# Expert loops of a routed mixture in three products of float32r halves

### Which function is being tuned?

```
for e in range(E):                      # E = 16 experts
    g = h @ w_gate[e].T                 # 256 -> 176
    u = h @ w_up[e].T                   # 256 -> 176
    out = silu(g) * u @ w_down[e].T     # 176 -> 256
    y = y + cw[:, e:e+1] * out          # cw is zero but for the top 6 (layer 0) or top 4 (layer 1)
```

### Which lines change?

Both products of the expert loops are computed as three products of float32r halves. The transposed tiles are split as they leave PSUM: ScalarE writes the high half, VectorE the difference. The weights are split as well, in quarters of an expert (304 columns): ScalarE writes the high halves to a second array, which lies over buffers idle by then (rows to be sent, slabs, part of x), and VectorE puts the low halves over the float32 weights. Some quarters are split during the last slab steps, some in one burst between slabs and loop, the rest during the first fifteen steps of the loop. Every expert gets at least one tile, so that tile i needs experts 0 to i at most. Two of three key loads for the attention that follows move to later tiles, the third behind the loop, and some small work of the first loop moves to later tiles. Buffers are laid out anew.

```diff
+WALL = E * WEXP
+QUARTER = WEXP // 4
+QUARTERS = 4 * E
+EARLY_EXPERTS = 6
+BEFORE = 4 * EARLY_EXPERTS, 8
+BURST = 4, 12
...
+        experts = arena
+        experts_lo = arena[:].bitcast(F32R)
+        experts_hi = [at("experts_hi0", [P, WALL], L_AT - (NT - TPB) * D, F32R), at("experts_hi1", [P, WALL], L_AT, F32R)]
...
+        def split_by(layer, step):
+
+            first = BEFORE[layer] + BURST[layer]
+            return min(QUARTERS, first - (QUARTERS - first) * (step + 2) // -16)
...
@@ SyncE, first loop
                 load_rows(0, i)
-                if i in (XG, 2 * XG, 3 * XG):
-                    load_keys(i // XG - 1)
+                if i == 54:
+                    sp.wait_ge(ey_done, 48)
+                    load_keys(0)
+                if i == 78:
+                    sp.wait_ge(ey_done, 72)
+                    load_keys(1)
...
@@ ScalarE
+            def experts_high(layer, first, last):
+                if last > first:
+                    cols = expert_cols(first, last)
+                    act.copy(experts_hi[layer][:, cols], experts[:, cols]).then_inc(e_hi, last - first)
...
+                if m >= 10:
+                    experts_high(0, 2 * (m - 10), 2 * (m - 10) + 2)
+            act.wait_ge(experts_in[1], 16 * (E - EARLY_EXPERTS))
+            experts_high(0, BEFORE[0], BEFORE[0] + BURST[0])
+            act.wait_ge(down_done, STEPS)
...
-                for i in range(first, last + 2):
-                    if i < last:
+                for i in range(first - 1, last + 2):
+                    if i + 1 < last:
+                        act.wait_ge(xt_done, i + 2)
+                        at_least(act, eup_done, i)
+                        act.copy(xTe_hi[:, (i + 1) % 2], bank[(i + 1) % 2][:, 0:D]).then_inc(xt_hi, 1)
+                    experts_high(layer, split_by(layer, i - first - 1), split_by(layer, i - first))
+                    if first <= i < last:
...
+                    if first + 1 <= i <= last:
+                        j = i - 1
+                        act.wait_ge(eht_done, j + 1)
+                        at_least(act, ey_done, j - 1)
+                        act.copy(hTe_hi[0:HALF_HID, j % 2], bank[4 + j % 2][0:HALF_HID, 0:D]).then_inc(eht_hi, 1)
...
+                if k >= 9:
+                    experts_high(1, 3 * (k - 9), min(3 * (k - 8), BEFORE[1]))
+            act.wait_ge(down_done, ALL_STEPS)
+            experts_high(1, BEFORE[1], BEFORE[1] + BURST[1])
             expert_tiles(1)
...
@@ VectorE
+            def experts_low(layer, first, last):
+                if last > first:
+                    cols = expert_cols(first, last)
+                    dve.wait_ge(e_hi, QUARTERS * layer + last)
+                    dve.tensor_tensor(experts_lo[:, cols], experts[:, cols], experts_hi[layer][:, cols].bitcast(F32),
+                                      ALU.subtract).then_inc(e_split, last - first)
...
-                        dve.wait_ge(xt_done, i + 2)
+                        dve.wait_ge(xt_hi, i + 2)
                         at_least(dve, eup_done, i)
-                        dve.tensor_copy(xTe[:, (i + 1) % 2], bank[(i + 1) % 2][:, 0:D]).then_inc(xt_evac, 1)
+                        dve.tensor_tensor(xTe_lo[:, (i + 1) % 2], bank[(i + 1) % 2][:, 0:D],
+                                          xTe_hi[:, (i + 1) % 2].bitcast(F32), ALU.subtract).then_inc(xt_evac, 1)
...
+                    experts_low(layer, split_by(layer, i - first - 1), split_by(layer, i - first))
...
-                        dve.tensor_copy(hTe[0:HALF_HID, j % 2], bank[4 + j % 2][0:HALF_HID, 0:D]).then_inc(eht_evac, 1)
...
+                        dve.tensor_tensor(hTe_lo[0:HALF_HID, j % 2], bank[4 + j % 2][0:HALF_HID, 0:D],
+                                          hTe_hi[0:HALF_HID, j % 2].bitcast(F32), ALU.subtract).then_inc(eht_evac, 1)
...
+            experts_low(1, BEFORE[1], BEFORE[1] + BURST[1])
             add_sum(NBLK)
...
@@ TensorE
+                        if i - first < E:
+                            pe.wait_ge(e_split, QUARTERS * layer + 4 * (i - first + 1))
...
                         for k in range(DK):
-                            last = pe.matmul(bank[2 + i % 2][:, 0:2 * HID], xTe[:, i % 2, P * k:P * (k + 1)],
-                                             experts[:, bass.ds(at[i] + 2 * HID * k, 2 * HID)],
-                                             start=k == 0, stop=k == DK - 1)
+                            part = slice(P * k, P * (k + 1))
+                            cols = bass.ds(at[i] + 2 * HID * k, 2 * HID)
+                            last = three(bank[2 + i % 2][:, 0:2 * HID],
+                                         (xTe_hi[:, i % 2, part], xTe_lo[:, i % 2, part]),
+                                         (experts_hi[layer][:, cols], experts_lo[:, cols]), k == 0, k == DK - 1)
...
-                            last = pe.matmul(bank[6 + j % 2][:, 0:D], hTe[0:HALF_HID, j % 2, P * k:P * (k + 1)],
-                                             experts[0:HALF_HID, bass.ds(at[j] + (2 * DK * HID + D * k), D)],
-                                             start=k == 0, stop=k == 1)
...
+                            last = three(bank[6 + j % 2][:, 0:D],
+                                         (hTe_hi[0:HALF_HID, j % 2, part], hTe_lo[0:HALF_HID, j % 2, part]),
+                                         (experts_hi[layer][0:HALF_HID, cols], experts_lo[0:HALF_HID, cols]),
+                                         k == 0, k == 1)
```

More of the change, by code:

```diff
@@ L66 @@
 NOWHERE = TOK
-TILES = ((TOK - BLK) * TOPK[0] + E * (P - 1)) // P, (TOK * TOPK[1] + E * (P - 1)) // P
+TILES = tuple((n * k + E * (P - 1) + E - k) // P for n, k in zip((TOK - BLK, TOK), TOPK))
 FIRST = 0, TILES[0]
@@ L86, in sem, with at @@
             return ctx.enter_context(nc.semaphore(name))
-        x = sb("x", [P, NT, D])
+        store_at = -(-nc.sbuf_base // 32) * 32
+        L_AT = WALL + NT * D
+        sb("store", [P, L_AT + WALL + XG * D])
+        def at(name, shape, offset, dt=F32):
+            return nc.alloc_sbuf_tensor_at(name, shape, dt, offset=store_at + 4 * offset)
+        arena = at("arena", [P, WALL], 0)
+        x = at("x", [P, NT, D], WALL)
+        x_lo1, x_hi1, third_hi = (at(n, [P, DK, BLK], L_AT + DK * BLK * k, F32R)
+                                  for k, n in enumerate(("x_lo1", "x_hi1", "third_hi")))
+        xT_routed = at("xT_routed", [P, TPB, D], L_AT + DK * BLK)
+        w2_at = L_AT + 3 * DK * BLK
+        w2 = at("w2", [P, 2, WCOLS], w2_at, F32R)
+        third_at = w2_at + 2 * WCOLS
+        third_lo, x_hi0, x_lo0 = (at(n, [P, DK, BLK], third_at + DK * BLK * k, F32R)
+                                  for k, n in enumerate(("third_lo", "x_hi0", "x_lo0")))
+        weights = at("weights", [P, E // HALF, BLK], third_at)
+        slab_at = third_at + 3 * DK * BLK
+        w_hi, w_lo = (at(n, [P, 2, WCOLS], slab_at + 2 * WCOLS * k, F32R) for k, n in enumerate(("w_hi", "w_lo")))
+        h_at = slab_at + 4 * WCOLS
+        h_hi, h_lo = (at(n, [P, 2, BLK], h_at + 2 * BLK * k, F32R) for k, n in enumerate(("h_hi", "h_lo")))
+        row_buf = at("row_buf", [P, NT, ROW], h_at + 4 * BLK)
+        raw_at = h_at + 4 * BLK + NT * ROW
+        w_raw = at("w_raw", [P, RAW, WCOLS], raw_at)
+        xT_last = at("xT_last", [P, TPB, DK, P], raw_at)
+        xg = at("xg", [P, XG, D], L_AT + WALL)
+        experts = arena
+        experts_lo = arena[:].bitcast(F32R)
+        experts_hi = [at("experts_hi0", [P, WALL], L_AT - (NT - TPB) * D, F32R), at("experts_hi1", [P, WALL], L_AT, F32R)]
         ident = sb("ident", [P, P])
@@ L119, in retention_mixture_layers @@
         last_sums = arena[:, 0:2 * NT * D].rearrange("p (n t d) -> p n t d", n=2, t=NT)
-        w2 = nc.alloc_sbuf_tensor_at("w2", [P, 2, WCOLS], F32R, offset=arena_at + 4 * E * WEXP)
         kT = val_buf[:, 0:DK * TOK].rearrange("p (k n) -> p k n", k=DK)
+        work_at = -(-nc.sbuf_base // 32) * 32
         work = sb("work", [P, 8 * BLK])
+        xTe_hi, xTe_lo, hTe_hi, hTe_lo = (
+            nc.alloc_sbuf_tensor_at(n, [P, 2, D], F32R, offset=work_at + 8 * D * k)
+            for k, n in enumerate(("xTe_hi", "xTe_lo", "hTe_hi", "hTe_lo")))
         def pair_of(at, width):
@@ L129, in retention_mixture_layers @@
         sg, sgc, h = (pair_of(2 * BLK * n, BLK) for n in range(3))
-        sge, he = (pair_of(2 * BLK + 2 * HID * n, HID) for n in range(2))
+        sge, he = (pair_of(8 * D + 2 * HID * n, HID) for n in range(2))
         table_at = [6 * BLK]
@@ L169, in retention_mixture_layers @@
         orec = sb("orec", [P, 2, HEADS])
-        onorm = sb("onorm", [P, 2, D])
+        ys_at = -(-nc.sbuf_base // 32) * 32
+        ys = sb("ys", [P, YS, D])
+        onorm = nc.alloc_sbuf_tensor_at("onorm", [P, 2, D], F32, offset=ys_at)
+        cwp = nc.alloc_sbuf_tensor_at("cwp", [P, TPB, P], BF16, offset=ys_at + 8 * D)
+        cwT = nc.alloc_sbuf_tensor_at("cwT", [P, BLK], BF16, offset=ys_at + 12 * D)
         q_t = sb("q_t", [P, 2, DK, P])
```

(89 more changed lines are left out.)

78 lines of the change are left out of this document (26 added, 52 removed).

### Where does the old version spend its time?

One profiled execution on the slowest core, in us unless ns is written; L12 is line 12 of the kernel. 1 busy time (PEld: TensorE's weight loads), 2 busy tenths in 40 slices (PEclk: granted clock), 3 DMA queues, 4 the chain that ended last, 5 costly groups with the idle time before them and its releaser, 6 DMA issues.

```text
span 911.6 us, 17228 instructions
## 1 busy us (share of the span) xinstructions
PE 796.5 (87%) x4417; PEld 589.2 (65%) x4417; DVE 469.3 (51%) x1318; ACT 316.0 (35%) x681; POOL 522.2 (57%) x495
## 2 busy tenths in 40 slices
PE   5887789999699999999969788688899999999980
PEld 3666568888467777777726454476676777777760
DVE  5474757786334444444447567537534444444434
ACT  4144355544133333333334434234222333333330
POOL 2195547777156666666653553767753666666660
PEclk9997889999799999999998889859799999999995
DMA  9900048896486776667668633239644767676758
GB/s 316 284 14 24 24 146 284 313 335 248 119 185 108 110 110 106 106 106 112 87 165 328 246 139 111 81 116 408 248 148 79 108 107 111 106 105 107 109 71 287
DMA packets 117290, 143.96 MB, mean 158 GB/s; under 512 B 34768, under 2 KB 101712, under 8 KB 114640
## 3 DMA queue, kind: packets, MB, share of 16 engines
q1 hardware_dynamic: 86768, 101.05, 35.9%
q0 software_dynamic: 30432, 41.83, 25.9%
HBM read 92.33 MB, written 56.79 MB: 164 GB/s over the span
## 4 chain that ended last, share of the span: by engine, by line
PE 62%; POOL 13%; DVE 8%; DMA 6%; issue 6%; SPq 4%; ACT 1%; POOLq 0%; DVEq 0%; ACTq 0%
PE psum L1548 20%; PE psum L1567 15%; POOL region L577 9%; PE psum L1557 4%; PE psum L1536 4%; PE psum L1628 3%; PE psum L1599 2%; DMA arena<-in_vals 2%; PE psum L1286 1%; PE psum L1287 1%; PE psum L1288 1%; PE psum L1280 1%; PE psum L1450 1%; DMA x<-in_x 1%; DMA arena<-last 1%
## 5 line engine op out<-in xcount | busy, mean ns | idle before, releaser
L1548 PE MATMUL psum<-arena,w_raw 128*128 x664 | 227.0, 465 | 3.6 <-DVE w_raw L1151 2.0
L595 POOL DMA_INDIRECT sums<-w_raw,meta x87 | 134.6, 1547 | 100.4 <-ACT w_raw L786 36.5
L635 POOL DMA_INDIRECT last<-w_raw,meta x79 | 123.4, 1562 | 90.5 <-ACT w_raw L786 82.8
L1567 PE MATMUL psum<-arena,w_raw 88*128 x664 | 170.6, 379 | 0.0
L577 POOL DMA_INDIRECT region<-arena,place_idx x136 | 141.3, 1039 | 41.1 <-issue 40.7
L1161 DVE COPY w_raw<-psum 88x256 f32<-88x256 f32 x166 | 69.8, 421 | 163.9 <-PE psum L1557 163.8
L1548 PEld LDWEIGHTS psum<-arena,w_raw 128*128 128x128 f32 x664 | 113.9, 191 | 41.6 <-issue 6.8
L786 ACT ACTIVATE w_raw<-psum,meta 128x256 f32<-128x256 f32 x166 | 78.7, 474 | 125.4 <-PE psum L1567 125.4
L1567 PEld LDWEIGHTS psum<-arena,w_raw 88*128 88x128 f32 x664 | 112.8, 190 | 9.2
L776 ACT ACTIVATE work<-psum 128x176 f32<-128x176 f32 x166 | 52.7, 318 | 179.9 <-PE psum L1548 179.9
L1151 DVE COPY w_raw<-psum 128x256 f32<-128x256 f32 x166 | 70.4, 425 | 76.7 <-PE psum L1536 76.7
(11 more groups left out here) (256 smaller groups left out, 1259.9 us busy)
## 6 DMA issues: line engine op xcount, KB each, us to landing
w_raw<-region SPq DMA_DIRECT2D x166, 128.0 KB
arena<-in_wexp SPq DMA_DIRECT2D x32, 608.0 KB
arena<-in_keys SPq DMA_DIRECT2D x14, 1024.0 KB, 5.3
w_raw<-in_w SPq DMA_DIRECT2D x25, 384.0 KB, 5.0
region<-xn SPq DMA_DIRECT2D x34, 144.0 KB
last<-in_pad SPq DMA_DIRECT2D x2, 2176.0 KB, 21.4
arena<-in_vals SPq DMA_DIRECT2D x4, 1088.0 KB, 9.5
arena<-last SPq DMA_DIRECT2D x8, 512.0 KB, 6.8
```

The costliest lines, as they stand in the source:

```text
L595: pool.indirect_dma_start(sums_d[i % SUMS], bass.IndirectOffsetOnAxis(ap=meta[:, i % META, 0:1].bitcast(U32), axis=0), ys[:, i % YS, :], N ...
L635: pool.indirect_dma_start(last_d[i % 2], bass.IndirectOffsetOnAxis(ap=meta[:, i % META, 0:1].bitcast(U32), axis=0), ys[:, i % YS, :], None ...
L1548: last = pe.matmul(bank[2 + i % 2][:, 0:2 * HID], xTe[:, i % 2, P * k:P * (k + 1)], experts[:, bass.ds(at[i] + 2 * HID * k, 2 * HID)], sta ...
L1567: last = pe.matmul(bank[6 + j % 2][:, 0:D], hTe[0:HALF_HID, j % 2, P * k:P * (k + 1)], experts[0:HALF_HID, bass.ds(at[j] + (2 * DK * HID + ...
```

### How fast was the old version?

| | before |
|---|---|
| device time, median of 3 | 913.48 us (911.71 to 914.41) |
| profiled execution: time, span | 913.41 us, 911.6 us |
| TensorE busy | 796.5 us (87%) |
| GpSimd / VectorE / ScalarE busy | 522.2 / 469.3 / 316.0 us |
| chain that ended last | TensorE 62%, GpSimd 13%, VectorE 8% |
| lines of the chain | L1548 20%, L1567 15%, GpSimd L577 9% |
| 300 to 420 us (first loop) | TensorE 120.00, VectorE 52.48, ScalarE 38.13, GpSimd 74.58 us busy; granted clock 1.00 |
| 720 to 840 us (second loop) | TensorE 119.59, VectorE 51.89, ScalarE 37.70, GpSimd 74.06 us busy; granted clock 1.00 |
| 180 to 220 us (slabs) | TensorE 40.00, VectorE 30.87, ScalarE 18.58 us busy |
| scatters L595 (first loop) | 87, started from 246.3 to 463.6 us |
| scatters L635 (second loop) | 79, started from 694.2 to 888.6 us |
| cast to float32r, 128x512, ScalarE L656 | 617 ns |
| subtraction to float32r, 128x512, VectorE L1103 | 688 ns |

### Faster or slower?

Run time went up by 2.8%.

The changed kernel takes 937.17 us (median of 4, 935.30 to 942.58) against 913.94 us for the kernel before on the same chip: ratio 1.0279, 95% interval 1.0244 to 1.0315. It is slower, and outside the range of the prediction. The execution profiled is the longest of the four (942.58 us, span 940.7 us).

The account below looks back on a forecast made before the run. The prediction took the scatters' alternation between two buffers to bound the expert loops, near 2.42 us a tile. About 15 us gained and 8 lost to splits gave 906 us, range 885 to 919.

Parts of the forecast that it names:

- a gain of 15 us in the expert loops: Both expert loops: a period near 2.42 us a tile takes 9 us off the first and 6 off the second.
- a loss of 8 us to the splitting of weights: Weight splits: about 6 us exposed before the second loop, and perhaps 2 us in the slab steps.
- the splits: Before the second loop, 3,648 columns split in one piece expose about 6 us; splits in the slab steps may cost 2.
- TensorE's term: Expert loops: a tile takes about 2.13 us instead of 2.49, 59 us less over 166 tiles if TensorE alone set the pace.
- That it would not come through: Expert loops: TensorE's 59 us would not be gained in full, since GpSimd's scatters take almost as long, 2.40 us a tile.
- the pace at 2.42 us a tile: Expected period of both expert loops, from scatters alternating between two buffers, against 2.53 and 2.49 us before.
- The 3.1 and 3.8 us of the forecast: Splits in one piece before the second loop: roughly 3.1 us on ScalarE, then 3.8 on VectorE, before the first tile's evacuation.
- the splits in the slab steps: First loop's weight splits put into the slab steps, where VectorE is 77% busy: may cost 2 us.

### Why was the prediction wrong?

The prediction was 906 us, with 885 to 919 as its range, from a gain of 15 us in the expert loops and a loss of 8 us to the splitting of weights. Measured were 937.17 us, 1.0279 times the kernel before.

**The main cause was not in the sum at all.** The attention that follows the first expert loop starts 27.8 us after the loop's last product, where it had started after 0.6 us; 21.54 us of that are a wait for keys. Its first score product waits for one count on which the keys of tiles 0, 1 and 3 arrive together, and tile 3's keys are now loaded after the loop, behind the landing of every scatter, eight loads of sums and the first values. With tile 3's keys counted apart, and no load moved, the changed kernel took 920.14 us instead of 937.17; with this one wait added to the kernel before, that took 927.33 us instead of 910.15. Both ways it is 17 us, about three quarters of the 23 us lost. It is not the whole 27.8 us. The first 6.3 us of the gap are a wait for the last output tile of the loop, which waits for a scatter to land; and the products with values wait for a load that is as late in either case: with the keys counted apart they started at 480.7 us instead of 498.6.

The step that failed: the prediction priced the arithmetic, the splits and the scatters, and put the moved key loads at nothing, without a reason; the runs show 17 us for them. The diff had the answer: the count went from tiles (0, 1, 2) to tiles (0, 1, 3) while the wait stayed at 48, and the load of tile 3's keys stands after the wait for all scatters. The Trainium skill, "DMA: Bandwidth & Descriptors", section "Why a DMA increments its semaphore by 16 and not by 1", says that where two loads in flight share one count, a wait for the first one's share can pass before that load has fully landed, because the second's completions fill the count. No run here shows that, but it is a reason to wait for the whole of a shared count, as this code does with 48.

**TensorE's term was right.** Products of 352 columns were put at 0.16 us and of 256 at 0.12 us; they started 0.16 and 0.11 us apart, and where nothing else held a tile back (quiet stretches of a run with the scatters going to four buffers) a tile took 2.12 to 2.15 us, against 2.13 forecast and 2.49 before. The Trainium skill, "FP8 and Floating Point Precision", section "TensorE Precision Notes", says that true float32 takes four passes through the array; the trace roughly agrees: a plain product of 352 columns took 0.60 us, a float32r one 0.16.

**That it would not come through was right, its size was not.** The prediction put the pace at 2.42 us a tile, from the two buffers that the scatters use in turn. Measured were 2.55 us in the first loop (scatters from 247.7 to 467.3 us) and 2.48 in the second (723.2 to 916.6), against 2.53 and 2.49 before: nearly all of the 15 us of gain never came. In the first loop TensorE did finish 5.1 us sooner, but the scatters finished no sooner, and the attention waits for them. The 31 us between forecast and measurement are thus, roughly, the 17 of the keys and these 15. Two runs show that TensorE had left the path: the kernel with tile 3's keys counted apart took 919.3 us (one run) with a third of the loops' products left out, and 920.1 with all of them, while in the kernel before the scatters hardly mattered (four buffers: 908.83 instead of 911.48 us). In the changed second loop ScalarE waited 43.1 us, in 44 waits, for scatters to land and free an output slot. With the scatters going to four buffers, two of them never read, 16 us came back (904.29 instead of 920.14 us, one run); part of what was left were late rows, 13.6 us of TensorE's waits in the loops, with SyncE issuing a tile's loads every 2.22 to 2.25 us.

The prediction had read one pair of scatters (4.79 us for two) as the pace of a whole loop and left out the stretches that break it. In the changed first loop four steps from scatter to scatter took 4.0, 6.1, 5.6 and 4.8 us; above 2.42 us each, they make 10.9 of the 11.5 us by which that loop missed its forecast. The first of them holds small work of GpSimd itself; the last three began 1.6 to 3.1 us after a 1 MB load of keys was issued (363.46, 424.40 and 456.32 us). That the key loads caused them was not tested; the kernel before has steps of 4.0 to 5.3 us around its own key loads, too.

**The splits.** About 6 us were forecast before the second loop; it started its scatters 8.1 us later after the last shared product than in the kernel before (17.9 us against 9.8). Without the splits in one piece ahead of that loop the start came 6.7 us sooner but the last scatter only 1.2 us, and the time was 921.04 us with an interval that overlaps that of the kernel with them. The splits within the first steps of the loop, or the scatters' pace, take the gain back; which of the two is open. The 3.1 and 3.8 us of the forecast came near the measured 3.23 and 3.96, but the prediction does not say how it got them: 0.62 and 0.69 us for 512 columns, scaled by columns, give 4.4 and 4.9. The first loop's first tile started 2.1 us later, where 2 was forecast for the splits in the slab steps. That agreement is not evidence: the same start lay at 231.2, 234.0 and 237.3 us in three traces without these splits, and at 234.0 to 236.1 in five with them.

What stays open: the some 10 us by which the kernel with tile 3's keys counted apart is still slower than the kernel before. Its trace, of the shortest of its four executions, shows 5 us of them: the second loop's last scatter comes 210.2 us after the last shared product instead of 204.2. Up to the attention's first score nothing is gained: TensorE ends its first loop some 6 us sooner, counted from the loop's start, and then waits 6.7 us longer for the last output tile. The runs say that neither TensorE nor the splits ahead of the second loop alone explain it.

### What carries over to other kernels?

When a diff moves a load, look up every wait that its semaphore feeds and what stands ahead of the load in its queue; a consumer that waits for the whole of a shared count waits for the last load on it. Where a second limit lies within 5% of the first (here 2.40 against 2.49 us a tile), shortening the first buys little more than the gap, and less where the second is uneven; a pace read from one pair of steps leaves out the steps that break it. Whether a busy engine sets the pace is told by leaving part of its work out.

### What did the runs show of the hardware?

- A scatter with accumulation of 128 rows of 1 KB occupies GpSimd for 1.54 us, and its transfer landed 3.9 us after issue in the first loop of the kernel before (median; 3.7 at least, 8.5 at most). In the changed first loop a scatter that started at 455.33 us, 1.0 us before the 1 MB load of tile 2's keys was issued, took 6.69 us to land, and a row load issued 2.4 us after that of tile 0's keys took 6.16 us.
- A cast of 3,648 columns to float32r took 3.23 us on ScalarE, the subtraction 3.96 us on VectorE; 512 columns took 0.62 and 0.69 us. A line through the two sizes gives 0.83 and 1.04 ns a column and some 0.19 and 0.15 us beside them, an estimate from these four times.
- After TensorE had stood idle for 9.19 us at the start of the changed second loop, its granted clock was 0.54 from 715 to 719 us, and products of 352 columns started 0.29 us apart; from 719 to 725 us it was 1.00, and they started 0.16 us apart. At the lower of its two levels, 1.2 instead of 2.4 GHz, a product of this size thus took 1.8 times as long.
